# Reordering the software pipeline of two cross-attention loops on TensorE, VectorE and ScalarE

## Chip, cores and metric

One core of one Trainium2 chip runs the whole program in one launch. The metric is device time in microseconds (us), from start to end of that launch; the lower, the better.

## What is computed

The reference is a four-layer decoder of twelve sublayers over `x` of shape (2, 1024, 256), all in float32. Each sublayer is `x = layernorm(x + f(x))`. Two of the twelve are multi-head cross attention over a context of 154 tokens, `L0_xattn` and `L3_xattn`, and only these two run the code that is changed:

```python
# L3_xattn; L0_xattn is the same with one key/value head for all 16 and no bias
q = query @ Wq + bq                     # 16 heads of 16 features
k, v = split(kv @ Wkv + bkv)
bias = -slopes[:, None, None] * rel     # ALiBi, only L3_xattn
scores = einsum('bhqd,bhkd->bhqk', q, k) * 16 ** -0.5 + bias
out = einsum('bhqk,bhkd->bhqd', softmax(scores), v)
return out @ Wo + bo
```

## The kernel before

`cross_attention` (L531) serves both sublayers. After the projections (`project`), it builds a block form of the keys: `Kb` holds, for one half `c` of the features (8 heads of 16 rows) and one batch `b`, 8 blocks of 154 columns, head `h`'s block being zero outside that head's 16 rows. So one matmul of 128 query tokens against `Kb` gives the scores of several heads side by side. `Kb` carries the factor -scale, so the maximum of a row becomes a minimum.

The loop that matters has 32 steps in each sublayer: 8 tiles of 128 query tokens x 2 feature halves x 2 batches. There is no planner: each engine's instructions are issued in the order in which the Python code writes them, and each engine runs its own in that order; semaphores (`wait_ge`, `then_inc`) hold an engine at the place where the wait stands. The work of step n, in three groups g of heads (3, 3 and 2 heads: 462, 462 and 308 columns):

- TensorE `score(n, g)` (L644): the scores of group g, into PSUM bank 3 * (n % 2) + g.
- VectorE `minima(n, g)` (L698 without bias; L693 in L3_xattn, which also adds the bias and writes the sum to SBUF): the row minimum of each head.
- ScalarE, the exponentials (L753): one activation per head, with the row sum accumulated. It signals `exp_done` behind the heads h = 3, 5 and 7.
- TensorE `turn(n, g)` (L652): four transposes of the probabilities into the same PSUM bank, each of the three groups waiting for its `exp_done`.
- VectorE `probs_out(n, 0)` and `probs_out(n, 2)` (L703), ScalarE `probs_out(n)` for group 1 (L742): copies of a bank of turned probabilities to SBUF, `PT`. They free the bank for `score(n + 2, g)`.
- VectorE `reciprocal` of the row sums (L723), GpSimd spreads it (L633), TensorE turns it (L668), ScalarE copies it out (`recip_out`, L735).
- TensorE `values(n)` (L664): 24 matmuls of `PT` with the values, then the transposition L668.
- VectorE `output(n)` (L708): the product with the reciprocal, into `OT`.

The twelve transposes of a step cut the 8 x 154 probabilities otherwise than the scores do: in pairs of heads (308 columns, cut 128, 128, 52), four pieces to a bank. So the first four need heads 0 to 2, the next four reach head 5, the last four head 7. The code signals after head 3 for the first, not after head 2:

```python
for g, (h0, nh) in enumerate(GROUPS):        # (0, 3), (3, 3), (6, 2)
    act.wait_ge(s["min_done"], 3 * n + g + 1)
    for h in range(h0, h0 + nh):
        ...
        if h in (3, 5, 7):
            last.then_inc(s["exp_done"], 1)
```

Order of a step in the kernel before. TensorE: the three scores of step n + 1, the three turns of step n, `values(n - 1)`. VectorE: the minima of n + 1, both copies of n, the reciprocal of n, `output(n - 2)`. ScalarE: exponentials h = 0, 1, 2 of n; the copy `probs_out(n - 1)`; h = 3; `recip_out(n - 2)`; h = 4 to 7.

Of the kernel before, what the change touches and what calls it, by code (L numbers as in the profile page):

```python
# [530 lines left out]
def cross_attention(nc, K, w, pre, scale, alibi=None):  # L531
# [6 lines left out]
    with ExitStack() as es:  # L538
# [3 lines left out]
        with ExitStack() as inside:  # L542
# [66 lines left out]
            with phase(nc, K.sems, names) as (block, s):  # L609
# [25 lines left out]
                @block.tensor  # L635
                def _(pe):
                    def score(n, g):
                        _, c, b = order[n]
                        if n >= 2 and g == 1:
                            pe.wait_ge(s["probs_out_act"], n - 1)  # L640
                        elif n >= 2:
                            pe.wait_ge(s["probs_out"], 2 * (n - 2) + 1 + g // 2)
                        h0, nh = GROUPS[g]
                        pe.matmul(sc(n, g)[:, 0:nh * CTX], QT[:, c, token(n):token(n) + P],  # L644
                                  Kb[:, c, b, h0 * CTX:(h0 + nh) * CTX], start=True, stop=True).then_inc(s["scored"], 1)

                    def turn(n, g):
                        pe.wait_ge(s["exp_done"], 3 * n + g + 1)
                        for j in range(4 * g, 4 * g + 4):
                            pair, i = divmod(j, PKT)  # L650
                            r = PAIR_ROWS[i]
                            last = pe.transpose(sc(n, g)[0:r, (j % 4) * P:(j % 4 + 1) * P], probs(n)[:, pair * PK + i * P:pair * PK + i * P + r], K.ident[:])  # L652
                        last.then_inc(s["turned"], 1)

                    def values(n):
                        _, c, b = order[n]
                        if n >= 2:
                            pe.wait_ge(s["out"], n - 1)
                        pe.wait_ge(s["probs_out"], 2 * n + 2)
                        pe.wait_ge(s["probs_out_act"], n + 1)  # L660
                        for i, r in enumerate(PAIR_ROWS):
                            for g in range(PAIRS_C):
                                own = slice(2 * HD * g, 2 * HD * (g + 1))
                                last = pe.matmul(K.bank[6 + n % 2][own, 0:P], Vb[0:r, c, b, i, g, :], PT[0:r, n % 2, PKT * g + i, :],  # L664
                                                 start=(i == 0), stop=(i == PKT - 1), skip_group_check=True)
                        last.then_inc(s["pv_done"], 1)
                        pe.wait_ge(s["recip_spread"], n + 1)
                        pe.transpose(K.bank[6 + n % 2][:, P:2 * P], Rx[:, n % 2, :], K.ident[:]).then_inc(s["recip_turned"], 1)  # L668

                    for g in range(3):  # L670
                        score(0, g)
                    for n in range(steps):
                        if n + 1 < steps:
                            for g in range(3):
                                score(n + 1, g)
                        for g in range(3):
                            turn(n, g)
                        if n >= 1:
                            values(n - 1)
                    values(steps - 1)  # L680

                @block.vector
                def _(dve):
                    def minima(n, g):
                        h0, nh = GROUPS[g]
                        dve.wait_ge(s["scored"], 3 * n + g + 1)
                        if alibi:
                            if g == 0 and n >= 2:
                                dve.wait_ge(s["turned"], 3 * (n - 1))
                            if g == 0:  # L690
                                dve.wait_ge(s["biased"], n // B + 1)
                            for h in range(h0, h0 + nh):
                                ins = dve.tensor_tensor_reduce(probs(n)[:, h * CTX:(h + 1) * CTX], sc(n, g)[:, (h - h0) * CTX:(h - h0 + 1) * CTX],  # L693
                                                               bias_of[:, (n // B) % 2, h, :], 1.0, -NEG, ALU.add, ALU.min, st(n, 0)[:, h:h + 1])
                        else:
                            if g == 0 and n >= 2:
                                dve.wait_ge(s["exp_done"], 3 * (n - 1))
                            ins = dve.tensor_reduce(st(n, 0)[:, h0:h0 + nh], sc(n, g)[:, 0:nh * CTX].rearrange("p (h k) -> p h k", h=nh), AX, ALU.min)  # L698
                        ins.then_inc(s["min_done"], 1)

                    def probs_out(n, g):
                        dve.wait_ge(s["turned"], 3 * n + g + 1)
                        dve.tensor_copy(PT[:, n % 2, 4 * g:4 * g + 4, :], sc(n, g)[:].rearrange("p (i k) -> p i k", i=4)).then_inc(s["probs_out"], 1)  # L703

                    def output(n):
                        dve.wait_ge(s["pv_done"], n + 1)
                        dve.wait_ge(s["recip_out"], n + 1)
                        dve.tensor_tensor(OT[:, order[n][1], token(n):token(n) + P], K.bank[6 + n % 2][:, 0:P], RT[:, n % 2, :], ALU.mult).then_inc(s["out"], 1)  # L708

                    for g in range(3):  # L710
                        minima(0, g)
                    for n in range(steps):
                        if n + 1 < steps:
                            for g in range(3):
                                minima(n + 1, g)
                        if n >= 2:
                            dve.wait_ge(s["pv_done"], n - 1)
                        probs_out(n, 0)
                        probs_out(n, 2)
                        dve.wait_ge(s["exp_done"], 3 * n + 3)  # L720
                        if n >= 2:
                            dve.wait_ge(s["recip_spread"], n - 1)
                        dve.reciprocal(st(n, 2), st(n, 1)).then_inc(s["recip_done"], 1)  # L723
                        if n >= 2:
                            output(n - 2)
                    output(steps - 2)
                    output(steps - 1)

                @block.scalar
                def _(act):  # L730
                    def recip_out(n):
                        act.wait_ge(s["recip_turned"], n + 1)
                        if n >= 2:
                            act.wait_ge(s["out"], n - 1)
                        act.activation(RT[:, n % 2, :], K.bank[6 + n % 2][:, P:2 * P], ACT.Copy).then_inc(s["recip_out"], 1)  # L735

                    def probs_out(n):

                        act.wait_ge(s["turned"], 3 * n + 2)
                        if n >= 2:  # L740
                            act.wait_ge(s["pv_done"], n - 1)
                        act.activation(PT[:, n % 2, 4:8, :], sc(n, 1)[:].rearrange("p (i k) -> p i k", i=4), ACT.Copy).then_inc(s["probs_out_act"], 1)  # L742

                    for n in range(steps):
                        if n >= 2:
                            act.wait_ge(s["turned"], 3 * (n - 1))
                            act.wait_ge(s["recip_done"], n - 1)
                        for g, (h0, nh) in enumerate(GROUPS):
                            act.wait_ge(s["min_done"], 3 * n + g + 1)
                            for h in range(h0, h0 + nh):  # L750
                                p = probs(n)[:, h * CTX:(h + 1) * CTX]
                                src = p if alibi else sc(n, g)[:, (h - h0) * CTX:(h - h0 + 1) * CTX]
                                last = act.activation(p, src, ACT.Exp, bias=st(n, 0)[:, h:h + 1], scale=-1.0, accum_out=st(n, 1)[:, h:h + 1])  # L753
                                if h in (3, 5, 7):
                                    last.then_inc(s["exp_done"], 1)
                                if h == 2 and n >= 1:
                                    probs_out(n - 1)
                                if h == 3 and n >= 2:
                                    recip_out(n - 2)
                    probs_out(steps - 1)  # L760
                    recip_out(steps - 2)
                    recip_out(steps - 1)
# [2812 lines left out]
```

## Time and profile before

| | |
|---|---|
| median of 3 runs | 3913.58 us (3906.69 to 3921.32) |
| profiled execution, time | 3921.32 us |
| profiled execution, span from first to last instruction | 3919.6 us |
| TensorE (PE) busy | 3098.0 us, 79% of the span |
| VectorE (DVE) busy | 2158.7 us, 55% |
| ScalarE (ACT) busy | 1529.5 us, 39% |
| GpSimd (POOL) busy | 714.2 us, 18% |
| mean granted TensorE clock | 0.884 of full speed |

The shares are means over twelve sublayers. The loop of L0_xattn runs from about 447 to 597 us of the span and that of L3_xattn from about 3289 to 3440 us; together they are about 302 us of the 3919.6. In the rows, PE is TensorE's matmul stream, PEld its loading of weights, DVE VectorE, ACT ScalarE; L652 is line 652 of the kernel; "[0.66 <-PE psum L668]" at a row's end is idle time of that engine before the instruction, and what ended it. A row of the timeline may hold several like instructions (x12), and its duration then runs from the start of the first to the end of the last. One float32 matmul is two instructions in these counts, a transposition is one.

### The profile page before, as it was taken

Reading aid. Unit: us, or ns where it says so; the run is one execution under the profiler, and the core shown is the slowest. Engines: PE = TensorE matmul, PEld = TensorE weight load, DVE = VectorE, ACT = ScalarE, POOL = GpSimd, SP = SyncE. Lnnn points to the kernel's source line nnn. Section 1 sums busy time; section 2 is a strip of 40 time slices with the busy share of each in tenths; the row PEclk is TensorE's granted clock in tenths of the full one; section 3 lists DMA queues with packets and bytes.
Section 4 is the critical chain, followed back from the end, with each engine's and each line's share of the span. In section 5 each row is a group of like instructions: output and inputs, shape, how many; then the busy total and the mean of one; then the engine's idle time right before and its main releaser. Section 6 shows DMA issues by size and latency. Waiting matters only on the chain. (4 is left out here: it accounts for less than half of the span.)

```text
span 3919.6 us, 51471 instructions
## 1 busy us (share of the span) xinstructions
PE 3098.0 (79%) x16852; PEld 1909.2 (49%) x16853; DVE 2158.7 (55%) x5116; ACT 1529.5 (39%) x4242; POOL 714.2 (18%) x735
## 2 busy tenths in 40 slices
PE   6585894846999997565976888988889777969994
PEld 3462562333666664234743555335453344645662
DVE  6447575344777774779934664226542375752223
ACT  4212582313777673530033442214422125822331
POOL 2201001021111110002503452014520021211113
PEclk9596996967999999787988999999999888968997
DMA  1000002010000000000000000000000000040112
GB/s 61 0 1 1 13 2 71 0 56 1 1 2 1 1 2 21 33 11 0 1 14 29 1 1 30 0 28 1 1 30 0 17 1 20 2 194 30 33 32 74
DMA packets 34785, 80.09 MB, mean 20 GB/s; under 512 B 8577, under 2 KB 23698, under 8 KB 30450
## 3 DMA queue, kind: packets, MB, share of 16 engines
q1 hardware_dynamic: 28738, 63.04, 4.5%
q0 software_dynamic: 4368, 11.93, 1.1%
q8 instruction: 128, 2.10, 0.2%
q10 hardware_dynamic: 1440, 2.12, 0.2%
q14 instruction: 111, 0.91, 0.1%
HBM read 63.05 MB, written 14.02 MB: 20 GB/s over the span
## 5 line engine op out<-in xcount | busy, mean ns | idle before, releaser
L2199 PE MATMUL psum<-XT,Q_heads 128*128 128x512 f32 (+3 forms) x768 | 299.1, 499 | 3.0 <-POOL Q_heads L2176 2.8
L2261 DVE TENSOR_SCALAR zero_marks<-psum 128x128 f32<-128x128 f32 (+7 forms) x256 | 192.0, 750 | 107.4 <-PE psum L2200 105.3
L2280 ACT ACTIVATE scores<-scores,min 128x128 f32<-128x128 f32 (+7 forms) x256 | 198.4, 775 | 85.8 <-DVE min L2263 82.7
L2263 DVE CUSTOM_DVE_ANT_0 scores<-psum,zero_marks 128x128 f32<-128x128 f32 (+7 forms) x256 | 193.8, 757 | 29.6 <-issue 0.5
L2207 PE MATMUL psum<-ident,scores 128*128 128x128 f32 x1152 | 175.2, 280 | 21.1 <-ACT probsT L2297 17.5
L2297 ACT ACTIVATE probsT<-psum 128x128 f32<-128x128 f32 (+7 forms) x256 | 163.0, 637 | 70.1 <-PE psum L2207 69.7
L3479 PE MATMUL psum<-Hn,W 128*128 128x512 f32 x384 | 169.5, 604 | 8.7 <-PEq L394 8.7
L3363 ACT ACTIVATE probs<-psum,stat 128x256 f32<-128x256 f32 (+1 forms) x256 | 115.8, 459 | 131.6 <-DVE stat L3327 131.5
L2207 PEld LDWEIGHTS psum<-ident,scores 128*128 128x128 f32 x1152 | 125.3, 142 | 84.2 <-issue 54.4
L2199 PEld LDWEIGHTS psum<-XT,Q_heads 128*128 128x128 f32 x768 | 129.6, 196 | 73.6 <-issue 65.4
L3259 PE MATMUL psum<-KT,Q_heads 128*128 128x256 f32 (+1 forms) x512 | 153.8, 406 | 7.5 <-DVE Q_heads L3300 7.5
L3351 POOL TENSOR_TENSOR probs<-probs,stat 128x512 f32<-128x512 f32 (+1 forms) x128 | 127.1, 993 | 169.9 <-DVE stat L3320 169.1
L1491 ACT ACTIVATE XT<-psum,b_of_tile 128x128 f32<-128x128 f32 x312 | 89.1, 369 | 171.5 <-PE psum L1401 171.5
L644 PE MATMUL psum<-Kblocks,QT 128*128 128x462 f32 (+1 forms) x384 | 147.7, 522 | 7.2 <-PEq L54 7.1
L1393 PE MATMUL psum<-W,x_gatheredT 128*128 x312 | 149.2, 602 | 1.8 <-DVE x_gatheredT L1448 1.8
L1409 PE MATMUL psum<-W,XT 128*128 x624 | 141.2, 379 | 1.0 <-ACT XT L1491 1.0
L1857 POOL TENSOR_TENSOR V_heads<-k_v_tokens,head_cols 128x1024 f32<-128x1024 f32 x32 | 75.6, 2363 | 299.1 <-ACT k_v_tokens L1849 299.1
L3225 POOL TENSOR_TENSOR straight<-straight,crossed 128x512 f32<-128x512 f32 x64 | 81.3, 1270 | 248.2 <-DVE crossed L3215 248.2
L3479 PEld LDWEIGHTS psum<-Hn,W 128*128 128x128 f32 x384 | 74.3, 194 | 103.9 <-issue 103.9
L1409 PEld LDWEIGHTS psum<-W,XT 128*128 128x128 f32 x624 | 115.5, 190 | 15.3 <-issue 1.2
L1453 DVE COPY XT<-psum 128x512 f32<-128x512 f32 x78 | 54.0, 692 | 112.8 <-PE psum L1401 107.5
L3495 DVE SCALAR_TENSOR_TENSOR GT<-psum,b,gelu 128x512 f32<-128x512 f32 x48 | 36.0, 751 | 141.5 <-ACT gelu L3489 141.5
(610 smaller groups left out, 7264.0 us busy)
## 6 DMA issues: line engine op xcount, KB each, us to landing
W<-in_L3f_W SPq DMA_DIRECT2D x16, 1024.0 KB, 21.2
L3f_y_rows<-y SPq DMA_DIRECT2D x39, 128.0 KB, 1.7
L0f_rows<-Xtok SPq DMA_DIRECT2D x2, 2048.0 KB, 8.6
W<-in_L0f_W SPq DMA_DIRECT2D x3, 1152.0 KB
Wqkv<-in_L2f_Wqkv SPq DMA_DIRECT2D x2, 1536.0 KB, 8.4
W<-in_L2f_W SPq DMA_DIRECT2D x2, 1536.0 KB
XT<-in_xT SPq DMA_DIRECT2D x1, 2048.0 KB, 7.7
Xtok<-in_xtok SPq DMA_DIRECT2D x1, 2048.0 KB, 13.0
```

The lines of the kernel that those rows point to most:

```text
L644: pe.matmul(sc(n, g)[:, 0:nh * CTX], QT[:, c, token(n):token(n) + P], Kb[:, c, b, h0 * CTX:(h0 + nh) * CTX], start=True, stop=True).then_i ...
L1393: ins = pe.matmul(K.bank[part][:], XgT[:, q, k, :], W1[:, bass.ds(at + (k * INTER + part * BLK), BLK)], start=(k == 0), stop=(k == DC - 1))
L1409: ins = pe.matmul(K.bank[4 + q][:, 0:D], HT[:, c, :], W2[:, bass.ds(at + c * D, D)], start=(c == 0), stop=(c == IC - 1))
L2199: pe.matmul(sc(i)[:, o:e], Qh[:, u % 2, h, :], KT[:, c, b * S + o:b * S + e], start=True, stop=(e < n), skip_group_check=True)
L2207: ins = pe.transpose(turned[:, kt * P:(kt + 1) * P], Sc[:, i % ROT, kt * P:(kt + 1) * P], K.ident[:])
L2261: dve.tensor_scalar(zero[:, i % 2, 0:n], sc(i)[:, 0:n], 0.0, -NEG, ALU.is_equal, ALU.mult)
L2263: dve.tensor_tensor_reduce(Sc[:, i % ROT, 0:n], sc(i)[:, 0:n], zero[:, i % 2, 0:n], 1.0, -NEG, ALU.add, ALU.min, low[:, i % ROT:i % ROT + ...
L2280: act.activation(p, p, ACT.Exp, bias=low[:, i % ROT:i % ROT + 1], scale=-1.0, accum_out=sums[:, u % 2, h:h + 1]).then_inc(s["exp_done"], 1)
L2297: act.activation(PT[:, i % SLOTS, 0:n], turned[:, 0:n], ACT.Copy).then_inc(s["pt_out"], 1)
L3259: pe.matmul(o, Qh[:, t % 2, g, hh, :], KT[:, g, t * P - P + ks.start:(t + 1) * P], start=True, stop=False, skip_group_check=True)
L3351: pool.tensor_tensor(v, v, inner(stat[:, t % 2, 2, 2 * g:2 * g + 2], ks.stop - ks.start), ALU.mult).then_inc(s["normed"], 1)
L3479: ins = pe.matmul(K.bank[2 * (n % 4) + part][:], W1[:, k, (part * HC + m) * P:(part * HC + m + 1) * P], Hn[:, k, j * BLK:(j + 1) * BLK], s ...
```

## The change

The semaphores stay, and so does every instruction that computes; their order changes on three engines, and one wait with it.

- TensorE: a step was "three scores of n + 1, three turns of n, values of n - 1". It becomes turn(n, 0), score(n + 1, 0), score(n + 1, 1), values(n - 1), turn(n, 1), score(n + 1, 2), turn(n, 2). The waits of the scores for the copies of two steps earlier, which stood at each score for its own bank, are put ahead of the first score, for all three copies.
- VectorE: `probs_out(n, 0)`, with its wait for `pv_done`, moves from behind the minima of n + 1 to ahead of them.
- ScalarE: `probs_out(n - 1)` moves from behind the exponential h = 2 of step n to ahead of the exponential h = 0 of step n.

```diff
                     def score(n, g):
                         _, c, b = order[n]
-                        if n >= 2 and g == 1:
+                        if g == 0 and n >= 2:
+                            pe.wait_ge(s["probs_out"], 2 * (n - 1))
                             pe.wait_ge(s["probs_out_act"], n - 1)
-                        elif n >= 2:
-                            pe.wait_ge(s["probs_out"], 2 * (n - 2) + 1 + g // 2)
...
                     for n in range(steps):
+                        turn(n, 0)
                         if n + 1 < steps:
-                            for g in range(3):
-                                score(n + 1, g)
-                        for g in range(3):
-                            turn(n, g)
+                            score(n + 1, 0)
+                            score(n + 1, 1)
                         if n >= 1:
                             values(n - 1)
+                        turn(n, 1)
+                        if n + 1 < steps:
+                            score(n + 1, 2)
+                        turn(n, 2)
                     values(steps - 1)
...
                     for n in range(steps):
+                        if n >= 2:
+                            dve.wait_ge(s["pv_done"], n - 1)
+                        probs_out(n, 0)
                         if n + 1 < steps:
                             for g in range(3):
                                 minima(n + 1, g)
-                        if n >= 2:
-                            dve.wait_ge(s["pv_done"], n - 1)
-                        probs_out(n, 0)
                         probs_out(n, 2)
...
                     for n in range(steps):
+                        if n >= 1:
+                            probs_out(n - 1)
                         if n >= 2:
                             act.wait_ge(s["turned"], 3 * (n - 1))
                             act.wait_ge(s["recip_done"], n - 1)
...
-                                if h == 2 and n >= 1:
-                                    probs_out(n - 1)
                                 if h == 3 and n >= 2:
                                     recip_out(n - 2)
```

## Rows read from the trace of the kernel before

**Rows 1.** Windows: PE, PEld, DVE, ACT, POOL busy, granted clock; four stretches.

```profile
530.00:590.00 60.00, 60.00 (x567) 39.26 (x566) 43.64 (x94) 50.61 (x238) 3.86 (x13) 1.00 0.01 2
1080.00:1090.00 10.00, 6.64 (x97) 5.35 (x100) 4.25 (x13) 5.69 (x13) 2.15 (x2) 1.00 0.01 2
2770.00:2780.00 10.00, 8.12 (x27) 3.55 (x25) 6.12 (x17) 5.34 (x14) 5.63 (x5) 1.00 0.01 3
3370.00:3430.00 60.00, 60.00 (x580) 38.88 (x570) 46.89 (x263) 52.39 (x236) 17.06 (x19) 1.00 0.01 2
```

**Rows 2.** Waits of L0_xattn's loop, 470 to 590 us: total, times, longest.

```profile
DVE stat L698 <- PE psum L644: 26.2, 26, 1.0
```

**Rows 3.** Timeline of TensorE, one step in L0_xattn's loop (start, duration).

```profile
523.04 2.24 PE L644 MATMUL psum<-Kblocks,QT 128*128 128x462 f32 x6
525.11 1.47 PE L652 MATMUL psum<-ident,probs 128*128 128x128 f32 x12
526.51 1.00 PE L664 MATMUL psum<-probsT,Vblocks 128*32 128x128 f32 x24
527.44 0.33 PE L668 MATMUL psum<-ident,recip_spread 128*128 128x128 f32 x1
527.61 2.24 PE L644 MATMUL psum<-Kblocks,QT 128*128 128x462 f32 x6
```

**Rows 4.** Timeline of ScalarE in the same step.

```profile
525.24 0.42 ACT L753 ACTIVATE probs<-psum,stat 128x154 f32<-128x154 f32 x1
...
525.60 0.42 ACT L753 ACTIVATE probs<-psum,stat 128x154 f32<-128x154 f32 x1
...
526.18 0.60 ACT L742 ACTIVATE probsT<-psum 128x512 f32<-128x512 f32 x1
526.68 0.38 ACT L753 ACTIVATE probs<-psum,stat 128x154 f32<-128x154 f32 x1
...
527.81 0.28 ACT L735 ACTIVATE recipT<-psum 128x128 f32<-128x128 f32 x1 [0.65 <-PE psum L668]
```

**Rows 5.** Timeline of VectorE in the same step.

```profile
524.02 1.80 DVE L698 TENSOR_REDUCE stat<-psum 128x3 f32<-128x462 f32 x3 [1.01 <-PE psum L644]
525.82 1.50 DVE L703 COPY probsT<-psum 128x512 f32<-128x512 f32 x2
```

**Rows 6.** Timeline of all engines at the last step of L0_xattn's loop.

```profile
591.41 0.33 PE L668 MATMUL psum<-ident,recip_spread 128*128 128x128 f32 x1
...
591.57 0.60 PE L652 MATMUL psum<-ident,probs 128*128 128x128 f32 x4
...
592.31 0.39 ACT L753 ACTIVATE probs<-psum,stat 128x154 f32<-128x154 f32 x1
...
592.85 1.36 PE L652 MATMUL psum<-ident,probs 128*128 128x128 f32 x8 [0.67 <-ACT probs L753]
```

**Rows 7.** Timeline of all engines at the last step of L3_xattn's loop.

```profile
3435.08 0.41 ACT L753 ACTIVATE probs<-probs,stat 128x154 f32<-128x154 f32 x1
...
3435.48 0.41 ACT L753 ACTIVATE probs<-probs,stat 128x154 f32<-128x154 f32 x1
...
3436.04 0.66 PE L652 MATMUL psum<-ident,probs 128*128 128x128 f32 x4 [0.74 <-ACT probs L753]
...
3436.85 0.62 PE L652 MATMUL psum<-ident,probs 128*52 128x128 f32 x4 [0.15 <-ACT probs L753]
...
3437.40 1.00 PE L664 MATMUL psum<-probsT,Vblocks 128*32 128x128 f32 x24
```

**Rows 8.** Groups by form in L0_xattn's loop: busy us, mean ns.

```profile
L703 DVE COPY probsT<-psum 128x512 f32<-128x512 f32 x53 | 36.6, 691 | 3.0
...
L644 PE MATMUL psum<-Kblocks,QT 128*128 128x308 f32 x54 | 18.4, 422 | 0.0
```

**Rows 9.** Timeline of TensorE's weight loads at the start of L0_xattn's loop.

```profile
448.05 0.33 PEld L644 LDWEIGHTS psum<-Kblocks,QT 128*128 128x128 f32 x1 [0.29 <-issue]
...
448.82 0.34 PEld L644 LDWEIGHTS psum<-Kblocks,QT 128*128 128x128 f32 x1 [0.44 <-issue]
```

## The prediction

> **What bounds the kernel now.** First I located the change: it touches nothing outside the two loops, some 302 us of the 3919.6 us span. The windows come first, because the page's shares are means over all sublayers. In both loops TensorE's matmul stream is busy for 60.00 of 60 us, at a granted clock of 1.00, ScalarE for 50.6 and 52.4, VectorE for 43.6 and 46.9 [rows 1]. The waits come next: inside the loop of L0_xattn no wait of TensorE is listed, while VectorE waits once in each step, 1.0 us, for the scores [rows 2]. Then the timeline of one step. On TensorE the rows touch each other: scores of n + 1 at 523.04, turns of n at 525.11, values of n - 1 at 526.51, the turned reciprocal at 527.44, the next scores at 527.61 [rows 3]. A step is thus 4.57 us of TensorE work: 2.07 scores, 1.40 turns, 0.93 values, 0.17 reciprocal. ScalarE has 0.65 us of idle time in it, ahead of the copy of the reciprocal [rows 4], VectorE 1.01 us [rows 5]. The reader should see that TensorE sets the pace without a hole, and that a new order of the same instructions has no hole to close there.
>
> **The change, part by part.** Nothing is removed or added: a step still holds 6 score instructions, 12 turns, 24 matmuls of values, 8 exponentials, three copies. Without stalls TensorE needs the same 4.57 us. So the question is which wait now ends late, and what TensorE can do meanwhile.
>
> *ScalarE's copy of group 1, moved to the front of its step.* It waits for turn(n, 1). Behind it, in ScalarE's order, stand all eight exponentials of step n + 1 and the copy of the older reciprocal. Before, three exponentials ran ahead of it, and the wait was all but over when it came up. Now turn(n + 1, 0) needs the exponentials up to h = 3 (the signal stands behind h = 3, not h = 2), and they start only after that copy. TensorE reaches turn(n + 1, 0) first of all in its step, ahead of the scores. This closes a chain from turn(n, 1) to turn(n + 1, 1), step by step for L0_xattn:
> - turn(n, 1), from its first to the end of its fourth transposition: 0.60, as at 591.57 [rows 6]; hand-over to ScalarE 0.04 (the reciprocal's turn ends at 527.44 + 0.33 = 527.77 [rows 3], ScalarE starts at 527.81 [rows 4]). Together 0.64.
> - the copy, to the start of the next activation: 526.18 to 526.68, 0.50 [rows 4].
> - from h = 0 to h = 3: three spacings of 0.36, 525.24 to 525.60 being one [rows 4]: 1.08.
> - from the start of a last exponential to the turn that waits for it, 592.31 to 592.85: 0.54 [rows 6].
>
> That is 2.76 us from turn(n, 1) to turn(n + 1, 0). TensorE has for that time turn(n, 1) itself (a third of 1.40, 0.47), score(n + 1, 2) (308 of 1232 columns of 2.07, 0.52) and turn(n, 2) (0.47): 1.46. It stands idle for 1.30 us in every step. Then the rest of its step runs on, all of it after that stall:
> - turn(n + 1, 0), four transpositions after a wait, to the next work: 3436.85 to 3437.40, 0.55 [rows 7].
> - scores 0 and 1: 924 of 1232 columns of 2.07, 1.55; values 0.93 [rows 3]; the reciprocal to the next turn 0.16, 591.41 to 591.57 [rows 6]. Together 2.64.
>
> The step becomes 2.76 + 0.55 + 2.64 = 5.95 us against 4.57: 1.38 more. In L3_xattn an exponential comes every 0.40 us (3435.08 to 3435.48) and the turn starts 0.56 after the last one (3436.04) [rows 7]: 0.64 + 0.50 + 1.20 + 0.56 = 2.90, a step of 6.09, 1.52 more than the same 4.57.
>
> *TensorE's common wait ahead of the first score.* It asks for all three copies of step n - 1 where one was enough. The last is VectorE's copy of group 2: turn(n, 2) takes 0.60 to its end, 0.04 to hand over, 0.69 for the copy [rows 8], 0.04 back, 1.37 in all, and TensorE would hold only turn(n + 1, 0) in that time. Here it costs nothing, because TensorE is already held: turn(n, 2) starts 0.47 + 0.52 after turn(n, 1), so the copy is through at 2.36, ahead even of the start of turn(n + 1, 0) at 2.76. If that cover were gone, the loop of this wait would be 1.37 plus TensorE's way from the first score to turn(n, 2), 1.55 + 0.93 + 0.16 + 0.47 + 0.52 = 3.63: a step of 5.00 us.
>
> *VectorE's first copy ahead of the minima.* The copy takes 0.69 [rows 8] and ends about when score(n + 1, 0) does, since turn(n, 0) runs just ahead of that score. Minima come from 1.0 to 2.4 us after the first score has started; the exponentials that need them start 3.8 us after it (2.64 + 0.64 + 0.50). Nothing is late. VectorE's own way round, from score(n + 1, 2) (0.26 for its first pass, 0.42 for its second [rows 8], 0.04), its minima (a quarter of 1.80 [rows 5], 0.45), copy and hand-over 0.73, then 3.11 of TensorE from the first score to that score again, is 5.01. Also covered.
>
> *Values ahead of turn(n, 1)* is the part that lengthens the chain: 1.09 of the 2.64 us.
>
> *What the trace doesn't show.* Up to five semaphore waits now stand ahead of the copy and h = 0: between nothing (ScalarE's spacings show none) and 0.04 each, one hand-over; I take nothing, as for waits long met. TensorE changes its kind of work more often: the four-piece turn may lie between 0.44 and 0.55, and other joints between 0 and 0.1; I take the middle. The bounds are some -0.1 and +0.4 us a step.
>
> **The sum.** From turn(0, 1) to turn(31, 1) there are 31 passes in each loop; filling and draining are counted as unchanged, within 3 us a loop. 31 x 1.38 + 31 x 1.52 = 42.8 + 47.1 = 89.9 us. Against the profiled execution (3921.3 us, of which 3919.6 span) this gives 4011. That execution is the slowest of three; from the median, 3913.6, the same sum gives 4003.5. I predict 4004 us, 2.3% slower.
>
> **The clock.** TensorE idles for 22% of the new step. Stretches of this trace with TensorE busy for 8.12 and even 6.64 of 10 us kept a granted clock of 1.00 [rows 1], so I count none lost. The Trainium skill warns otherwise (TensorE: Matmul & The Clock Gate, "A second HAM failure mode: psum-queue depth-cycling"): an engine that idles briefly between groups of matmuls as it cycles through PSUM banks can swing between its two clock levels. This trace's two stretches don't agree with it; its price is the second rival's.
>
> **Rivals.**
> 1. *VectorE's way is the longer one.* If ScalarE's chain were over 0.95 us a step shorter than I have it (the copy's wait met early, for instance), 5.00 us a step would be left: 62 x 0.43 = 27 us, 3941. Against it: each of its four pieces is a row. Chance 0.07.
> 2. *The clock falls in part of the loops.* At half clock the score instructions were 0.77 us apart (weight loads at 448.05 and 448.82 [rows 9]) against 0.385 (462 of 1232 columns of 2.07, halved for its two instructions). Doubling TensorE's share of the chain adds 1.55 for scores, 1.0 for values and reciprocal, about 0.8 for the two turns: 3.35 a step. A tenth of the loops at that level gives 62 x 0.335 = 21 us, 4025; half of them 104 us, 4108. For it: the longer idle time. Against: rows 1. Chance 0.10, from a tenth on.
> 3. *TensorE stays full.* The chain of 2.76 would have to fit into 1.46, half of it; then the step stays at 4.57 and the time at 3914. Only if ScalarE had the copy's result far sooner. Chance 0.05.
> 4. *It gets faster.* TensorE busy for 60.00 of 60 us is a record, not yet a floor: its weight loads are busy for only 39 us of them [rows 1]. If the new neighbours let matmuls overlap more and the chain above fell within TensorE's work, the joints now spent (the 1.40 us of turns against 12 x 0.109 = 1.31 by their own spacing, which is (1.47 - 0.60) / 8 from twelve in one row and four in another [rows 3, 6], and 0.06 at the reciprocal) could go: 0.15 x 62 = 9 us, 3904. To pass 0.5% it would need 0.32 us a step, all joints twice over. Chance 0.03. The Trainium skill (Perfetto Trace Analysis, "Identifying the Most-Contended Engine") says that the busy share of matmuls is no measure of how near TensorE is to its limit, and to look at the weight loads; with those at 65% it would leave this rival room.
>
> **How the numbers follow.** My own chain has 0.75, with its own range 3994 to 4030 from the bounds above (-0.1 and +0.4 us on 62 steps). To hold 8 in 10 the range reaches down past it toward rival 1 and up into rival 2: 3975 to 4045. No change from measurement is told below about 0.5%, 20 us. Slower by more: my chain, rivals 1 and 2, 0.92. Within: 0.05. Faster: 0.03.
>
> **What would show it.** In both loops: the first turn of a step preceded by idle time of TensorE, near 1.3 us in L0_xattn and 1.4 in L3_xattn, ended by ScalarE's exponentials; ScalarE idle ahead of L742, ended by L652; a step of 5.95 and 6.09 us; no TensorE wait for L703; granted clock 1.00; every instruction's duration as before. An L644 wait for L703 with 5.0 us a step would show rival 1; score instructions 0.77 us apart, rival 2. I am wrong if exponentials h = 0 to 3 start before the copy's wait ends, or if another engine waits elsewhere for longer than 5.95 us a step.

## The result: slower by 2.5%, and the profile after

The changed kernel takes 4005.5 us (median of 4 runs, 4001.8 to 4016.1) against 3914.8 us before (4 runs, 3906.7 to 3921.3): a ratio of 1.0246, 95% interval 1.0227 to 1.0265. (The two medians alone give 1.0232; all eleven executions of the changed kernel on record, 4001.8 to 4018.3 us, have a median of 4010.2.) The profiled execution took 4016.2 us, its span is 4014.5 us.

The two loops account for the difference. From the first score instruction to the end of the last output they take, in the profiled executions:

| | L0_xattn | L3_xattn | rest of the span |
|---|---|---|---|
| before | 150.2 us | 151.7 us | 3617.7 us |
| after | 195.1 us | 199.8 us | 3619.6 us |

That is 44.9 + 48.1 = 93.0 us of 94.9 us.

Windows of the kernel after, one stretch in each loop (columns as in [rows 1]: PE, PEld, DVE, ACT, POOL busy, granted clock):

```profile
480.00:540.00 60.00, 47.90 (x431) 28.21 (x430) 33.63 (x71) 37.23 (x180) 2.94 (x10) 1.00 0.01 1
3350.00:3410.00 60.00, 47.21 (x426) 27.88 (x427) 35.79 (x195) 38.63 (x176) 13.94 (x15) 1.00 0.01 2
```

TensorE, full in [rows 1], is now busy for 80% and 79% of the time, at a granted clock of 1.00 as before. The waits of the stretch from 480 to 600 us (total us, times, longest) name what holds it:

```profile
ACT probsT L744 <- PE psum L651: 45.5, 20, 2.3
...
PE psum L651 <- ACT probs L757: 24.2, 20, 1.2
DVE probsT L705 <- PE psum L651: 19.5, 20, 1.0
```

In each of the twenty steps TensorE waits for the exponentials (1.2 us at most) and ScalarE's copy waits for the turns (2.3 us at most). The view of the kernel before, of which [rows 2] shows a line, has no wait of TensorE and none of ScalarE's copy. No score instruction (L643) waits here for a copy of VectorE (L705). The timeline of TensorE shows one step, which answers to [rows 3]:

```profile
541.61 0.60 PE L651 MATMUL psum<-ident,probs 128*128 128x128 f32 x4
542.04 0.68 PE L643 MATMUL psum<-Kblocks,QT 128*128 128x308 f32 x2
542.56 0.60 PE L651 MATMUL psum<-ident,probs 128*52 128x128 f32 x4
544.37 0.66 PE L651 MATMUL psum<-ident,probs 128*128 128x128 f32 x4 [1.21 <-ACT probs L757]
544.87 1.72 PE L643 MATMUL psum<-Kblocks,QT 128*128 128x462 f32 x4
546.51 1.00 PE L663 MATMUL psum<-probsT,Vblocks 128*32 128x128 f32 x24
547.44 0.33 PE L667 MATMUL psum<-ident,recip_spread 128*128 128x128 f32 x1
547.61 0.60 PE L651 MATMUL psum<-ident,probs 128*128 128x128 f32 x4
```

(The 24 instructions of the values are twelve float32 matmuls, two instructions each.) The order of the new step is turn 1 (541.61), score 2, turn 2, then a hole of 1.21 us, turn 0 (544.37), scores 0 and 1, values, reciprocal, and turn 1 again at 547.61: 6.00 us. ScalarE in the same step, answering to [rows 4]:

```profile
542.24 0.60 ACT L744 ACTIVATE probsT<-psum 128x512 f32<-128x512 f32 x1 [2.28 <-PE psum L651]
542.74 0.38 ACT L757 ACTIVATE probs<-psum,stat 128x154 f32<-128x154 f32 x1
...
543.83 0.40 ACT L757 ACTIVATE probs<-psum,stat 128x154 f32<-128x154 f32 x1
...
544.19 0.30 ACT L737 ACTIVATE recipT<-psum 128x128 f32<-128x128 f32 x1
```

The copy starts at 542.24, 0.63 after turn 1 did; h = 0 at 542.74, h = 3 at 543.83, turn 0 at 544.37. In L3_xattn TensorE shows the same with a longer hole, and 6.14 us from turn 0 to turn 0:

```profile
3399.76 0.66 PE L651 MATMUL psum<-ident,probs 128*128 128x128 f32 x4 [1.35 <-ACT probs L757]
...
3405.90 0.65 PE L651 MATMUL psum<-ident,probs 128*128 128x128 f32 x4 [1.35 <-ACT probs L757]
```

### The profile page after: what moved, and what is told of

Read it like the earlier page. It is cut to its first block and busy times, and to the rows that moved or that the text cites. A ratio compares the mean times of both kernels' runs of the same rounds, so it can differ in the third digit from the quotient of the medians.

```text
span 4014.5 us, 51524 instructions
## 1 busy us (share of the span) xinstructions
PE 3109.4 (77%) x16845; PEld 1899.8 (47%) x16853; DVE 2164.0 (54%) x5116; ACT 1524.2 (38%) x4242; POOL 713.3 (18%) x735
## 5 line engine op out<-in xcount | busy, mean ns | idle before, releaser
L651 PE MATMUL psum<-ident,probs 128*128 128x128 f32 (+1 forms) x768 | 118.4, 277 | 81.0 <-ACT probs L757 81.0
L643 PE MATMUL psum<-Kblocks,QT 128*128 128x462 f32 (+1 forms) x384 | 156.7, 518 | 7.1 <-PEq L54 7.1
L651 PEld LDWEIGHTS psum<-ident,probs 128*128 128x128 f32 (+1 forms) x768 | 83.8, 129 | 114.4 <-ACT probs L757 99.6
L705 DVE COPY probsT<-psum 128x512 f32<-128x512 f32 x128 | 88.3, 690 | 68.7 <-PE psum L651 68.7
```

## The experiments

Each kernel was compared with the kernel before on the same chip. "Step" is the distance of like instructions of TensorE in the timeline, L0_xattn / L3_xattn. "Loops" is what both loops took together above the 301.9 us of the kernel before, in the profiled execution. In the names, T, V and S stand for TensorE's, VectorE's and ScalarE's part of the change.

| kernel | ratio to before (95% interval) | step, us | loops, us |
|---|---|---|---|
| before | | 4.57 / 4.57 | |
| the change: T + V + S | 1.0246 (1.0227 to 1.0265) | 6.00 / 6.14 | +93.0 |
| T + V | 1.0104 (1.0084 to 1.0124) | 5.18 / 5.23 | +40.7 |
| T | 1.0189 (1.0172 to 1.0206) | 5.73 / 5.82 | +75.2 |
| V | 1.0142 (1.0125 to 1.0159) | 5.22 / 5.48 | +55.5 |
| S | 0.9999 (0.9985 to 1.0014) | 4.57 / 4.57 | +1.5 |
| V + S | 1.0023 (1.0009 to 1.0038) | 4.57 / 4.75 | +8.5 |
| change, signal behind h = 2 | 1.0167 (1.0150 to 1.0184) | 5.64 / 5.73 | +68.6 |
| change, signal behind h = 4 | 1.0340 (1.0310 to 1.0371) | 6.54 / 6.71 | +136.3 |
| change, signals behind h = 5 | 1.0423 (1.0405 to 1.0440) | 6.91 / 7.11 | +163.5 |
| change, values last | 1.0053 (1.0036 to 1.0071) | 4.82 / 4.96 | +22.0 |
| values last, signal behind h = 2 | 1.0008 (0.9994 to 1.0021) | 4.57 / 4.57 | +2.1 |
| T with values last + V | 1.0010 (0.9995 to 1.0025) | 4.57 / 4.66 | +5.3 |
| T with own waits + V | 1.0051 (1.0033 to 1.0069) | 4.90 / 4.93 | +23.6 |

The pair T + S was not run.

**The length of the chain: one exponential less, one more.** The first signal of the exponentials is moved, nothing else.

```diff
-                                if h in (3, 5, 7):
+                                if h in (2, 5, 7):
```

> The changed kernel, with the first signal of the exponentials behind h = 2 instead of h = 3 (the first four transpositions need heads 0 to 2 only). Theory: the chain loses one exponential, 0.36 us in L0_xattn and 0.41 in L3_xattn, in each of 31 passes: steps of 5.64 and 5.73 us, 24 us less than the changed kernel, 3982 us; TensorE's idle time before its first turn falls from 1.21 to 0.85 us. Rival (VectorE's way round or TensorE's own order sets the step): 4005 us, unchanged.

Measured: 3983.6 us, ratio 1.0167 against 1.0246, and a step of 5.64 us; the hole shrinks from 1.21 to 0.84 us (timeline of TensorE, L0_xattn):

```profile
541.53 0.60 PE L651 MATMUL psum<-ident,probs 128*128 128x128 f32 x4
...
543.93 0.66 PE L651 MATMUL psum<-ident,probs 128*128 128x128 f32 x4 [0.84 <-ACT probs L757]
...
547.17 0.60 PE L651 MATMUL psum<-ident,probs 128*128 128x128 f32 x4
```

The opposite edit:

```diff
-                                if h in (3, 5, 7):
+                                if h in (4, 5, 7):
```

> The changed kernel with the first signal of the exponentials behind h = 4, one exponential and the copy of the reciprocal (0.16 us) later than h = 3. Theory: the chain grows by 0.52 us in L0_xattn and 0.57 in L3_xattn in each of 31 passes, steps of 6.52 and 6.71 us, 34 us above the changed kernel, 4039 us. Rival (the step of the changed kernel is set elsewhere, with the chain only close to it): less than 34 us more, down to none.

Measured: 4056.4 us, ratio 1.034; a step of 6.54 and 6.71 us, a hole of 1.75:

```profile
542.60 0.60 PE L651 MATMUL psum<-ident,probs 128*128 128x128 f32 x4
...
545.91 0.66 PE L651 MATMUL psum<-ident,probs 128*128 128x128 f32 x4 [1.75 <-ACT probs L757]
...
549.14 0.60 PE L651 MATMUL psum<-ident,probs 128*128 128x128 f32 x4
```

The step follows the chain in both directions, by the very length of the exponential (and of the copy of the reciprocal) that is taken out or put in: 5.64, 6.00, 6.54. So the chain through ScalarE's copy is what sets the step of the changed kernel, and no other limit on the step lies within 0.36 us below it.

The loops of the second kernel grew by more than the steps say, 43.3 us over the changed kernel's against 31 x (0.54 + 0.57) = 34.4. In L3_xattn three of its steps took 8.39 us instead of 6.71. The timeline of TensorE has the first of them:

```profile
3375.50 0.97 PE L651 MATMUL psum<-ident,probs 128*128 128x128 f32 x4 [1.91 <-ACT probs L757]
3376.26 3.13 PE L643 MATMUL psum<-Kblocks,QT 128*128 128x462 f32 x4
3379.33 1.00 PE L663 MATMUL psum<-probsT,Vblocks 128*32 128x128 f32 x24
...
3383.89 0.66 PE L651 MATMUL psum<-ident,probs 128*128 128x128 f32 x4 [1.91 <-ACT probs L757]
```

Scores 0 and 1 take 3.07 us to the values (3376.26 to 3379.33), not 1.64, and turn 0 takes 0.76 us (3375.50 to 3376.26), not 0.50. The three steps make up 5 us of the 9 that are missing; some 2 us more went into filling and draining each loop. The windows of the step before, of this one, and of its scores alone (PE, PEld, DVE, ACT, POOL busy, granted clock):

```profile
3368.80:3375.50 6.70, 4.79 (x43) 2.82 (x44) 3.55 (x19) 4.00 (x19) 0.97 (x2) 1.00 0.00 0
3375.50:3383.90 8.40, 6.49 (x44) 3.50 (x44) 3.73 (x20) 4.01 (x19) 1.81 (x2) 0.80 0.01 4
3376.30:3379.00 2.70, 2.70 (x5) 0.98 (x4) 1.50 (x7) 0.37 (x2) 0.72 (x1) 0.50 0.03 9
```

At a granted clock of 0.50, TensorE ran the scores of this step at the lower of its two clock levels, 1.2 GHz. That is the mechanism of the prediction's second rival, at a hole of 1.91 us, where the changed kernel has 1.35. One more run made the hole longer again.

```diff
-                                if h in (3, 5, 7):
-                                    last.then_inc(s["exp_done"], 1)
+                                if h in (5, 7):
+                                    last.then_inc(s["exp_done"], 2 if h == 5 else 1)
```

> The changed kernel with the first two signals of the exponentials both behind h = 5, one exponential later than h = 4. In the kernel with h = 4 the hole ahead of turn 0 is 1.75 us in L0_xattn and 1.91 in L3_xattn; all steps of L0_xattn took 6.54 us, but 3 of those of L3_xattn took 8.39 instead of 6.71, with a mean granted clock of 0.80. Chain theory: 6.90 and 7.12 us a step, 31 x (0.36 + 0.41) = 24 us above that kernel, 4080 us, if the clock falls no more often than there. Clock theory (the longer hole of TensorE is what lets the clock fall): holes of 2.1 and 2.3 us, and steps of about 8.6 and 8.8 us at the lower clock in both loops, more than the 3 in L3_xattn; each adds 1.7 us, so 10 of them would give 4095 us. If no step of L0_xattn falls to the lower clock and those of L3_xattn stay at 3, the hole's length is not the cause.

Measured: 4082.2 us, ratio 1.0423. The step is 6.91 and 7.11 us, as the chain has it; 1 step of L0_xattn and 4 of L3_xattn took 8.4 and 8.6 us. The one of L0_xattn, from turn 0 to turn 0 (timeline of TensorE):

```profile
546.86 0.66 PE L651 MATMUL psum<-ident,probs 128*128 128x128 f32 x4 [2.12 <-ACT probs L757]
...
555.28 0.66 PE L651 MATMUL psum<-ident,probs 128*128 128x128 f32 x4 [2.12 <-ACT probs L757]
```

So 5 slow steps of 62, against 3 with the shorter holes and none in the changed kernel. The price was nearer the chain theory's 4080 than 4095. That the hole lets the clock fall is argued and not shown: 3 and 5 are counts of one execution each, the length of the whole step grew along with the hole, and the hole's length alone does not sort the falls. With the signal behind h = 4, 29 of the 30 holes of 1.75 us in L0_xattn were followed by full clock, and only the turns behind the last ran slow. And in the last step of L0_xattn in the kernel with VectorE's move alone (V, below), whose loop has holes of 0.39 us, the lower clock came behind a hole of 1.54 us (a row of its timeline, a row of its windows):

```profile
613.40 0.66 PE L652 MATMUL psum<-ident,probs 128*128 128x128 f32 x4 [1.54 <-ACT probs L753]
...
615.40:618.60 3.20, 3.20 (x44) 1.62 (x42) 1.23 (x4) 0.48 (x2) 0.30 (x1) 0.50 0.02 5
```

**ScalarE's order restored (T + V).**

```diff
                     for n in range(steps):
-                        if n >= 1:
-                            probs_out(n - 1)
...
+                                if h == 2 and n >= 1:
+                                    probs_out(n - 1)
```

> The changed kernel with ScalarE's order as it was before (its copy of group 1 behind the exponential h = 2); TensorE's and VectorE's new orders stay. Theory (the chain through ScalarE's copy sets the step): the copy now holds only h = 3, the chain shrinks to 0.63 + 0.50 + 0.54 = 1.67 us before the first turn, and 1.67 + 0.50 + 1.64 + 0.93 + 0.17 = 4.91 us a step falls below VectorE's way round, 1.37 + 1.64 + 0.93 + 0.17 + 0.43 + 0.52 = 5.06. So a step of about 5.06 us in both loops, 62 x 0.49 = 30 us above before: 3945 us; TensorE's wait moves from the exponentials to VectorE's copy of group 2. Rival (TensorE's new order and its common wait are what costs, wherever ScalarE's copy stands): the step stays near 6.0 us, 4000 us or more.

Measured: 3963.3 us, ratio 1.0104, a step of 5.18 us. Over half of the loss goes with one moved copy. Timeline of all engines:

```profile
543.31 0.68 PE L643 MATMUL psum<-Kblocks,QT 128*128 128x308 f32 x2
...
543.83 1.36 PE L651 MATMUL psum<-ident,probs 128*52 128x128 f32 x8
...
544.03 0.48 DVE L700 TENSOR_REDUCE stat<-psum 128x2 f32<-128x308 f32 x1 [1.50 <-PE psum L643]
...
544.47 0.69 DVE L705 COPY probsT<-psum 128x512 f32<-128x512 f32 x1
...
545.21 1.82 PE L643 MATMUL psum<-Kblocks,QT 128*128 128x462 f32 x4
...
546.96 1.00 PE L663 MATMUL psum<-probsT,Vblocks 128*32 128x128 f32 x24
...
548.05 0.60 PE L651 MATMUL psum<-ident,probs 128*128 128x128 f32 x4
```

What is left is VectorE's way round: score 2 starts at 543.31, its minima at 544.03, the copy of group 2 behind them at 544.47 (turn 2, which that copy also needs, is through at the same moment, 543.83 + 0.60 + 0.04), over at 545.16, and the next scores at 545.21. (The last four of the eight turns at 543.83 are turn 0, so TensorE's row shows hardly a hole.) The expected 5.06 missed by 0.12: scores that begin on this wait take 1.75 us to the values (545.21 to 546.96), not the 1.64 of the changed kernel.

**The common wait split up again (T with own waits + V).** As the last kernel, with the scores' old waits:

```diff
-                        if g == 0 and n >= 2:
-                            pe.wait_ge(s["probs_out"], 2 * (n - 1))
+                        if n >= 2 and g == 1:
                             pe.wait_ge(s["probs_out_act"], n - 1)
+                        elif n >= 2:
+                            pe.wait_ge(s["probs_out"], 2 * (n - 2) + 1 + g // 2)
```

> As the run with ScalarE's order restored, and each score again waits for its own bank's copy only, as before. Theory: VectorE's way round through the common wait is gone, and what is left is ScalarE's short chain, 4.91 us a step in L0_xattn and 0.63 + 0.50 + 0.56 + 3.24 = 4.93 in L3_xattn: 62 x 0.35 = 22 us above before, 3937 us, some 8 us below the run with the common wait. Rival (the common wait costs nothing): the same time as that run, 3945 us.

Measured: 3942.8 us, ratio 1.0051, a step of 4.90 and 4.93 us. So the common wait costs 17 us of loop time (40.7 - 23.6) once ScalarE's chain is short; the expectation had 8, from a step of 5.06 for T + V that was 5.18. In the changed kernel it is covered: the list of its waits above has none of a score. (Taking the common wait out of the changed kernel was not tried.)

**The values at the end of the step.**

```diff
-                        if n >= 1:
-                            values(n - 1)
                         turn(n, 1)
                         if n + 1 < steps:
                             score(n + 1, 2)
                         turn(n, 2)
+                        if n >= 1:
+                            values(n - 1)
```

> The changed kernel with the values of n - 1 moved from ahead of turn(n, 1) to the end of the step. Theory: 1.10 us leave the part of the chain that follows the stall and go under it: 2.76 + 0.50 + 1.64 = 4.90 us a step in L0_xattn, 2.90 + 0.50 + 1.64 = 5.04 in L3_xattn, 31 x (0.33 + 0.47) = 25 us above before: 3940 us; TensorE idle some 0.2 to 0.4 us a step. Rival (the wait costs 1.4 us wherever the values stand): 4005 us.

Measured: 3939.7 us, ratio 1.0053, steps of 4.82 and 4.96 us. (0.08 us less than expected: scores 0 and 1 take 1.56 us to a turn, 1.64 to the values.) With all three engines' moves in place, the place of 1.10 us of TensorE work decides 71 us of the 93. With this and one more saving the loss should vanish:

> The changed kernel with the values at the end of the step and ScalarE's order as before. Theory: 1.67 us of chain fit under TensorE's 0.43 + 0.52 + 0.45 + 1.10 = 2.5 us of other work, VectorE's last copy (1.37) under values and first turn: TensorE never waits in the loop, and the step is what the new order costs in joints alone, 4.57 to 4.66 us. 3915 to 3920 us. Rival (the common wait ahead of the first score stalls TensorE anyway): 3930 us or more, with a wait of L643 for L705.

(The edits are those of the kernel above and of T + V together.) Measured: 3924.7 us against 3921.6, ratio 1.0010, no difference that the runs can tell (above the expected 3915 to 3920, but so was the kernel before beside it). The other pairing:

> The changed kernel with the values at the end of the step and the first signal behind h = 2. Theory: the two savings seen one at a time add up until TensorE is full: 2.39 + 0.50 + 1.56 = 4.45 us in L0_xattn is under its 4.57 of work, 2.51 + 0.50 + 1.56 = 4.57 in L3_xattn is level with it. Both loops at 4.57 to 4.65 us a step, 3915 to 3920 us. Rival (TensorE's new order has a price of its own): 3925 us or more.

(The edits are the values at the end and `h in (2, 5, 7)`.) Measured: 3919.3 us, ratio 1.0008, no difference, 4.57 us a step:

```profile
541.12 0.60 PE L651 MATMUL psum<-ident,probs 128*128 128x128 f32 x4
...
542.08 0.60 PE L651 MATMUL psum<-ident,probs 128*52 128x128 f32 x4
542.61 1.00 PE L663 MATMUL psum<-probsT,Vblocks 128*32 128x128 f32 x24
...
543.70 0.60 PE L651 MATMUL psum<-ident,probs 128*128 128x128 f32 x4
544.14 1.72 PE L643 MATMUL psum<-Kblocks,QT 128*128 128x462 f32 x4
545.70 0.60 PE L651 MATMUL psum<-ident,probs 128*128 128x128 f32 x4
```

TensorE's instructions in this other order take the same 4.57 us as in [rows 3]: the reordering has no price of its own here, and the changed kernel's loss is waiting. The rows also show what the work ahead of the values costs. Turn 2 takes 0.53 us to the values (542.08 to 542.61), where turn 0 takes 0.44 to the scores (543.70 to 544.14); scores 0 and 1 take 1.56 us to a turn (544.14 to 545.70), where in the changed kernel they took 1.64 to the values. So 0.09 us lie ahead of the values wherever they stand.

**Each part alone.** ScalarE's move on the kernel before:

```diff
                     for n in range(steps):
+                        if n >= 1:
+                            probs_out(n - 1)
...
-                                if h == 2 and n >= 1:
-                                    probs_out(n - 1)
```

> The kernel before with ScalarE's move alone. Theory: in the old order of TensorE the next first turn comes 4.1 us after turn(n, 1), which covers the 2.76 us of the chain; ScalarE's own way round, 0.63 + 0.50 + six exponentials and the copy of the reciprocal up to the next turn(n + 1, 1), is 3.6 us. Nothing is late: 3915 us within 0.3%, TensorE busy for the whole loop. Rival (the place of ScalarE's copy costs by itself): a step of up to 6.0 us, 4005 us.

Measured: 3921.6 us against 3918.2, ratio 0.9999. The same two lines that cost 52 us of loop time on top of the other parts cost nothing here.

TensorE's order and common wait on the kernel before (the first two parts of the diff of the change):

> The kernel before with TensorE's new order and common wait alone; VectorE and ScalarE as before. Theory: VectorE now makes both copies behind the minima of n + 1, so from score(n + 1, 2) to the next first score there are 0.68 + 0.04 + 0.48 + 1.40 + 0.04 = 2.64 us, and TensorE's 3.17 from there back to score 2: 5.8 us a step, 62 x 1.24 = 77 us, 3992 us, TensorE waiting for L705. Rival (TensorE's order costs little by itself, ScalarE's copy is all): under 3950 us.

Measured: 3994.9 us, ratio 1.0189, a step of 5.73 us in L0_xattn and 5.82 in L3_xattn, near the expected 5.8; TensorE now waits for VectorE, which makes both its copies behind the minima (timeline of TensorE, two steps):

```profile
535.36 1.82 PE L643 MATMUL psum<-Kblocks,QT 128*128 128x462 f32 x4 [0.57 <-DVE probsT L705]
...
541.09 1.82 PE L643 MATMUL psum<-Kblocks,QT 128*128 128x462 f32 x4 [0.57 <-DVE probsT L705]
```

VectorE's move on the kernel before (the third part of the diff):

> The kernel before with VectorE's move alone: its copy of group 0 ahead of the minima. Theory: the minima of n + 1 now start only when turn(n, 0) is done and copied, 1.35 us after it starts; from there the exponential h = 7 of n + 1 ends at 5.8 us in L0_xattn and 6.1 in L3_xattn, where TensorE would want turn(n + 1, 2) at 5.5. Two steps then take 9.44 and 9.75 us, 4.72 and 4.87 a step: 31 x (0.15 + 0.30) = 14 us, 3929 us. Rival (as costed in the prediction, covered at nothing): 3915 us.

Measured: 3976.1 us, ratio 1.0142, four times the expected loss: a step of 5.22 and 5.48 us. Both theories missed. The timeline of all engines has the wait that I had left out:

```profile
541.07 1.47 PE L652 MATMUL psum<-ident,probs 128*128 128x128 f32 x12
...
541.78 0.69 DVE L703 COPY probsT<-psum 128x512 f32<-128x512 f32 x1 [2.19 <-PE psum L652]
542.39 1.56 DVE L698 TENSOR_REDUCE stat<-psum 128x3 f32<-128x462 f32 x3
...
543.13 0.39 ACT L753 ACTIVATE probs<-psum,stat 128x154 f32<-128x154 f32 x1 [1.49 <-DVE stat L698]
...
544.24 0.60 ACT L742 ACTIVATE probsT<-psum 128x512 f32<-128x512 f32 x1
...
544.90 1.56 PE L644 MATMUL psum<-Kblocks,QT 128*128 128x462 f32 x4 [0.39 <-ACT probsT L742]
...
546.29 0.93 PE L652 MATMUL psum<-ident,probs 128*128 128x128 f32 x7
```

Turns at 541.07, VectorE's copy at 541.78, the minima at 542.39, h = 0 of the next step not before 543.13 (ScalarE had stood idle for it), ScalarE's copy behind h = 2 at 544.24, and score 1 waits for that copy until 544.90, in the middle of its group; the next turns at 546.29. If so, ScalarE's move must repair it:

> The kernel before with VectorE's and ScalarE's moves, TensorE in its old order. VectorE's move alone gave 5.22 us a step, because TensorE's score(n + 2, 1) waits for ScalarE's copy of step n and that copy stood behind the exponentials h = 0 to 2 of n + 1, whose minima now came late. Theory: with ScalarE's copy ahead of those exponentials that wait is met early; what is left is the exponentials themselves, h = 7 ready for turn(n + 1, 2) at 5.3 us in L0_xattn against 5.5 wanted, at 5.65 in L3_xattn: 3915 to 3920 us. Rival (VectorE's move costs by itself, wherever the copy stands): 3970 us or more.

(The edits are those of V and S together.) Measured: 3927.8 us, ratio 1.0023, 4.57 us a step in L0_xattn and 4.75 in L3_xattn. That is 8 us above the expected 3915 to 3920, for the step of L3_xattn stayed 0.18 us longer; the rival's 3970 is ruled out. The copy's place was the main cause: with V, ScalarE's move gains 47 us; with T + V, it loses 52. VectorE's move has two faces as well: alone it costs 56 us, on top of T it saves 35 (75.2 to 40.7).

## Why the prediction was right, point by point, and where it fell short

- **The bound.** TensorE's 4.57 us a step was taken as the least that the work needs. In the new order with the values last and a short chain it is again 4.57 us (ratios 1.0008 and 1.0010), with weight loads busy for 38 of 60 us, as in [rows 1] where rival 4 had pointed at them. No order tried went below it; that none can is not shown.
- **The chain.** Its four pieces up to the first turn were put at 0.64, 0.50, 1.08 and 0.54; they are 0.63, 0.50, 1.09 and 0.54, in sum 2.76 as predicted. Behind the stall, the turn takes 0.50 and not 0.55, scores 0 and 1 take 1.64 and not 1.55, values and reciprocal 1.10 and not 1.09. The scores were sized by their share of columns; the 0.09 us ahead of the values, which [rows 3] hide in the 1.40 of the turns, came with the values to their new place. The step is 6.00 against 5.95 and 6.14 against 6.09. The idle time, put near 1.3 and 1.4 us, reads 1.21 and 1.35.
- **The sum.** 89.9 us predicted, 93.0 in the loops; 31 passes in each of two loops, each 0.05 us short, are the missing 3.1 us. The time, 4004 us, was 1.5 us off the median of the four runs and 6 us off that of all eleven. The first is luck: time outside the loops moves by more (last section). The lower end of the chain's own range, 3994, does not follow from its bound: -0.1 us on 62 steps gives 3998.
- **ScalarE's order as the cause.** Shown by shortening and lengthening the chain. That the move is harmful "by itself" would be wrong: alone it costs nothing, and next to VectorE's move it helps.
- **The common wait costed at nothing, with cover.** Right, and without the cover it costs, as stated. The price named for it was short: 5.00 us a step against 5.18 and 5.23. Scores 0 and 1 take 1.75 us there and not 1.55, and of these 0.20 us one half lies ahead of the values and the other in the start on a wait.
- **VectorE's move costed at nothing.** Right for this kernel, where no wait for VectorE shows. But the prediction checked it only with the other two moves in place, and did not see that they are its cover. On the kernel before it costs 56 us of loop time, through ScalarE's copy and the wait of score 1.
- **Joints between kinds of work, 0 to 0.1 us each.** There is one of 0.09 us ahead of the values, in the kernel before too, so that TensorE's full step did not grow. Besides, a start behind a wait is dearer.
- **The clock.** Counted as keeping its level: right, no step of the changed kernel is longer than its neighbours, and the granted clock is 1.00. The chance of 0.10 for the rival was not idle, though: with a hole of 1.91 us, 0.6 more than the kernel has, it came in 3 steps of 31. The Trainium skill (TensorE: Matmul & The Clock Gate, "A second HAM failure mode: psum-queue depth-cycling") has the clock swing between its two levels in a bf16 kernel whose TensorE often idles briefly between groups of matmuls. The traces with the signals behind h = 4 and h = 5 agree with it, in 3 and 5 steps of 62; that of the changed kernel does not.

## What to carry to other kernels

Where one engine is full, look first for what a new order can lose; none of the thirteen changed kernels here gained. Write down the chain from each wait to the next start of that engine, and subtract the work it has in the meantime; the rows of the kernel before gave each piece within 0.1 us. Parts of a reordering don't add up (loop times here: +75, +56 and +2 us alone, +41 and +9 in two of the pairs, +93 together), so each part's cover has to be looked up among the other parts, and every waiter of a moved instruction checked, not only the one that the move was meant for. Put work that no engine of the chain waits for, here the values, into the place where the full engine would stand still.

## What the runs showed of the hardware that I had not expected

- A wait of TensorE costs some 0.06 to 0.10 us more than its length: a turn takes 0.44 us to the scores in full flow and 0.50 when it is the waiting instruction, and scores 0 and 1 take 1.64 us to the values behind a turn and 1.75 when the first of them waits. That the start of the values costs 0.09 us, behind turns and behind scores alike, came as a second surprise.
- A hole of TensorE of 1.9 to 2.3 us in every step was followed, in a few of them, by a stretch at the lower clock, 1.5 to 1.7 us dearer. The holes of 1.21 and 1.35 us of the changed kernel never were, one of 1.54 us in another kernel was.
- Code that is the same in all kernels took different times, from one execution to the next. The kernel before alone took from 3903 to 3930 us in its runs. The first loop begins at 450.8 us in the profiled execution with the signal behind h = 4 and at 439.9 us in the one behind h = 2, with nothing changed ahead of it, and the part outside the loops was between 3604 us and 3621 us in all profiled executions. The windows from the start of the span to that loop (columns as above), first behind h = 2:

```profile
0.00:439.90 439.90, 280.81 (x1254) 181.50 (x1256) 246.04 (x480) 123.51 (x275) 67.52 (x99) 0.81 0.05 17
```

and behind h = 4:

```profile
0.00:450.80 450.80, 291.73 (x1254) 191.25 (x1256) 246.15 (x480) 123.42 (x275) 67.52 (x99) 0.78 0.05 16
```

The counts of instructions are the same in both, but the granted clock of the stretch was 0.81 and 0.78, and TensorE was busy for 11 us longer. VectorE and ScalarE were busy for the same time within 0.1 us. So a loop's own length in the trace is the sharper measure of an edit in it. Why the clock differs from one execution to the next is open.
